# Eight sums of node features and first bias, moved ahead of the counting stage on POOL

## The edit

POOL does the eight sums in a row, as soon as `x` and the three bias vectors have landed, before its first wait for a bank. Before, it did one behind each of the first eight tail adds. The sums themselves, their operands and their semaphore are the same.

```diff
             pool.wait_ge(s_x, 16)
             pool.wait_ge(s_bias, 3 * 16)
+            for b in range(NB):
+                pool.tensor_tensor(xn[:, b, :], xn[:, b, :], b0_s, ALU.add).then_inc(xb_set, 1)
             for b in range(BANKS - 1):
                 pool.wait_ge(main_out, b + 2)
                 pool.wait_ge(tail_out, b + 1)
                 wide_to = min(SPAN, N - (b + 1) * WIDE)
                 d = slice((b + 1) * WIDE, (b + 1) * WIDE + wide_to)
                 pool.tensor_tensor(cnt[:, :, d], cnt[:, :, d], tails[:, b % 4, :, 0:wide_to], ALU.add).then_inc(tail_added, 1)
-                if b < NB:
-                    pool.tensor_tensor(xn[:, b, :], xn[:, b, :], b0_s, ALU.add).then_inc(xb_set, 1)
```

## What the kernel has to compute

```python
adj = zeros((n, n)).at[edge_index[0], edge_index[1]].set(1.0) + eye(n)
degree = adj.sum(axis=1, keepdims=True)
d_inv_sqrt = where(degree > 0, rsqrt(degree), 0.0)
out = (d_inv_sqrt * adj * d_inv_sqrt.T) @ (x @ weight) + bias
...
x = _layernorm(x + out, axis=-1)
```

## Baseline

| | |
|---|---|
| Median of three runs | 1042.64 us (1041.74 to 1043.2) |
| The profiled execution, its own time | 1044.15 us |
| Its span | 1042.5 us |
| POOL busy over the span | 407.5 us (39%) |
| DVE busy over the span | 779.9 us (75%) |
| PE busy over the span | 959.4 us (92%) |
| Node features `x` (2 MB), issued at 3.23 us | 16.7 us to landing |
| Last bias vector, issued at 11.34 us | 10.6 us to landing |
| First tail add on POOL | 37.74 us |
| Last tail add on POOL | 99.97 us |
| Mean DVE busy time of one count table, 48.0 to 60.2 us | 12.17 us / 15 = 811 ns |
| The same, 75.3 to 83.4 us | 7.95 us / 15 = 530 ns |

### Its profile

One profiled execution on the slowest core, in us unless ns is written; L12 is line 12 of the kernel. 1 busy time (PEld: TensorE's weight loads), 2 busy tenths in 40 slices (PEclk: granted clock), 3 DMA queues, 4 the chain that ended last, 5 costly groups with the idle time before them and its releaser, 6 DMA issues.

```text
span 1042.5 us, 17345 instructions
## 1 busy us (share of the span) xinstructions
PE 959.4 (92%) x4706; PEld 723.0 (69%) x4707; DVE 779.9 (75%) x1435; ACT 615.4 (59%) x969; POOL 407.5 (39%) x407
## 2 busy tenths in 40 slices
PE   6676997899899999999979999999989999998997
PEld 2333775567677777777766788888867777776886
DVE  4785955688889898889863696774348888898675
ACT  2366633788799888888814032334467777775410
POOL 1343101777777777777532222134000000062060
PEclk9776899899999999999989999999999999999999
DMA  7001433888988888888642000017853332204001
GB/s 282 2 2 74 202 132 94 260 275 265 292 273 276 261 253 258 266 259 253 191 183 102 1 1 1 1 64 296 265 142 77 85 82 62 62 1 162 2 31 50
DMA packets 62578, 152.11 MB, mean 146 GB/s; under 512 B 8240, under 2 KB 25392, under 8 KB 62256
## 3 DMA queue, kind: packets, MB, share of 16 engines
q1 hardware_dynamic: 41392, 82.08, 24.5%
q0 software_dynamic: 21120, 69.22, 21.5%
HBM read 130.30 MB, written 20.97 MB: 145 GB/s over the span
## 4 chain that ended last, share of the span: by engine, by line
PE 57%; POOL 19%; issue 9%; DVE 5%; ACT 4%; DMA 4%; SPq 1%; ACTq 0%; DVEq 0%; POOLq 0%
POOL arena L538 18%; PE ps L327 7%; PE ps L329 7%; PE ps L328 7%; PE ps L1115 6%; PE ps L1127 5%; PE ps L1148 5%; PE ps L1136 5%; PE ps L865 3%; DMA arena<-messages_dram,src_i 3%; PE ps L973 2%; PE ps L988 1%; PE ps L1226 1%; PE ps L1219 1%; DVE arena L1368 1%
## 5 line engine op out<-in xcount | busy, mean ns | idle before, releaser
L538 POOL DMA_INDIRECT arena<-messages_dram,src_i x264 | 254.7, 965 | 142.7 <-issue 140.5
L1503 DVE SCALAR_TENSOR_TENSOR msg_lo<-ps,msg_hi 128x1024 fp32r<-128x1024 f32 x132 | 161.4, 1222 | 10.8 <-ACT msg_hi L717 3.5
L708 ACT ACTIVATE ps<-arena 128x1024 f32<-128x1024 f32 x132 | 135.5, 1027 | 45.0 <-DMA arena<-messages_dram,src_i 32.5
L717 ACT ACTIVATE msg_hi<-ps 128x1024 fp32r<-128x1024 f32 x132 | 133.6, 1012 | 1.9 <-PE ps L973 1.8
L973 PE MATMUL ps<-w1e_hi,attr_hi 128*128 128x512 f32 x264 | 109.3, 414 | 21.6 <-ACT ps L708 19.1
L988 PE MATMUL ps<-msg_hi,oh_edge 128*128 128x512 f32 x264 | 105.0, 398 | 2.7 <-DVE msg_lo L1503 1.4
L973 PE MATMUL ps<-w1e_hi,attr_lo 128*128 128x512 f32 x264 | 104.4, 395 | 0.0
L973 PE MATMUL ps<-w1e_lo,attr_hi 128*128 128x512 f32 x264 | 104.1, 394 | 0.0
L988 PE MATMUL ps<-msg_lo,oh_edge 128*128 128x512 f32 x264 | 103.4, 392 | 0.0
L1620 DVE CUSTOM_DVE_ANT_0 arena<-ps,arena 128x1024 f32<-128x1024 f32 x64 | 78.1, 1221 | 25.1 <-PE ps L1127 18.7
L804 ACT ACTIVATE arena<-ps 128x512 f32<-128x512 f32 x128 | 69.5, 597 | 45.1 <-PE ps L1136 45.1
(11 more groups left out here) (303 smaller groups left out, 2008.8 us busy)
## 6 DMA issues: line engine op xcount, KB each, us to landing
arena<-in_attr_t_dram SPq DMA_DIRECT2D x132, 128.0 KB, 3.8
queries_keys_dram<-stage SPq DMA_DIRECT2D x16, 512.0 KB, 4.9
k_h<-queries_keys_dram SPq DMA_DIRECT2D x16, 512.0 KB, 7.0
arena<-messages_dram,src_i POOLq DMA_INDIRECT x264, 4.2
counts_dram<-arena SPq DMA_DIRECT2D x1, 4096.0 KB, 11.1
turned_counts_dram<-arena SPq DMA_DIRECT2D x8, 512.0 KB, 2.8
arena<-counts_dram SPq DMA_DIRECT2D x1, 4096.0 KB, 15.3
q_h<-queries_keys_dram SPq DMA_DIRECT2D x16, 256.0 KB, 5.1
```

What stands on the lines that cost most here:

```text
L538: pool.indirect_dma_start(out=gath[:, u, j * D:(j + 1) * D], out_offset=None, in_=p_dram, in_offset=bass.IndirectOffsetOnAxis(ap=src_i[:, ...
L708: act.activation(pair(u), gath[:, u % SLOTS, :], ACT.Copy).then_inc(seeded, 1)
L717: act.activation(msg_hi[:, u % PAIRS, :], pair(u), ACT.Relu).then_inc(hi_set, 1)
L1503: dve.scalar_tensor_tensor(msg_lo[:, u % PAIRS, :], pair(u), 0.0, msg_hi[:, u % PAIRS, :].bitcast(F32), ALU.max, ALU.subtract).then_inc(lo ...
```

## Measured

Change in run time: -0.51%.

The kernel after takes 1038.16 us (median of 10 runs, 1034.13 to 1039.28) against 1042.91 us of the kernel before, measured beside it. The ratio is 0.9949, with a 95% interval from 0.9941 to 0.9958: the change takes 4.75 us off, where 2.5 us had been forecast.

A forecast was written before the change was run, and what follows sets the result against it. The counting stage was taken as bound in turns by DVE's table builds, PE's blocks of `x @ weight` and SP's releases. 2.3 + 0.5 - 0.3 = 2.5 us off gave 1040.1 us, range 1037.4 to 1042.8 us.

The forecast's parts named there:

- this mechanism: Counting stage: a POOL sum of about 1.6 us beside DVE's tables seems to cost DVE over 1 us.
- A term too small by a wrong reading: Tables from 48.1 us, before PE's next block: about eight at 530 instead of 811 ns, 2.3 us off.
- The step that failed: Stretch from 62 us: tables could give up to 2.1 us, but chain mostly through SP's reads, so 0.5 us counted.
- The early place of the sums: From about 22 to 33.5 us: sums slow the first ten tables to perhaps 1 us, mostly just fitting; 0.3 us charged.
- The way to the other side: Early sums delay first tables 2 us at PE's first groups; SP and bank waits absorb later gain; about 1044.8 us.

## Afterwards

### Why the prediction was right in its direction and small in its size

- The main cause. The change is faster because POOL's sums read SBUF while DVE builds its count tables (one instruction each, with two inputs in SBUF), and PE waits for those tables. In the kernel before, a table beside a sum took 1.61 us and one with POOL idle 0.54 us; the mean was 811 ns from 48 us on and 673 ns from 62 us, and after the change 509 and 531 ns. When POOL did work of nearly equal length at the old places that only wrote SBUF, the tables stayed at 509 ns and the kernel took 1034.9 us; when it did additions there that read SBUF, the tables went back to 811 ns and the kernel to 1043.0 us, 1.0004 of before. The prediction named this mechanism. The Trainium skill, page "SBUF — State Buffer", section "Who interferes with whom", states that a DVE instruction with two SBUF inputs contends with a GpSimd instruction that reads SBUF, "not with one that only writes it"; the two runs agree with both halves, though no run changed the reading alone and kept the kind of instruction.
- A term too small by a wrong reading. Behind the block of `x @ weight` that PE starts at 41.5 us, DVE's tables are on the chain of waits up to PE's next block. The prediction said that they would give 2.3 us, as about eight tables at 530 in place of 811 ns. The way from the start of one block to the start of the next gave 3.40 us (14.39 to 10.99 us). The 6.55 us of the chain were six tables, not eight, so 1.09 us each: 811 ns is the mean over fifteen tables, most of which had no sum beside them. Six at 530 ns would have given 3.4 us. The trace says the same by sums: three of them ran beside these tables, and with these three put back seven tables took 7.03 in place of 3.82 us, 1.07 us for each sum, and the way took 14.47 us.
- The step that failed. The prediction counted 0.5 us for the next such way, from the block at 55.9 us to the one at 68.8 us, because the chain of waits before ran there through SP's reads of what each group needs. It gave 2.29 us (12.97 to 10.68 us), and with the sums that ran there put back it took 12.75 us, with the tables on its chain. SP did its reads at that time, but PE was waiting for tables, as its timeline of the kernel before has it (start, busy time, and in brackets the idle time in front with what ended it):

```profile
64.62 0.34 PE L897 MATMUL ps<-arena 128*128 128x128 bf16 x3 [1.20 <-DVE arena L1368]
65.39 0.50 PE L897 MATMUL ps<-arena 128*128 128x128 bf16 x3 [0.43 <-DVE arena L1368]
66.89 0.50 PE L897 MATMUL ps<-arena 128*128 128x128 bf16 x3 [1.00 <-DVE arena L1368]
67.61 1.43 PE L897 MATMUL ps<-arena 128*128 128x128 bf16 x9 [0.23 <-SPq L373]
```

  In the kernel after, one wait for DVE is left there:

```profile
60.38 0.97 PE L897 MATMUL ps<-arena 128*128 128x128 bf16 x6 [0.44 <-DVE arena L1368]
```

  The chain had followed only the last of the waits before, 0.23 us, and from there all of SP's reads back to 62.8 us; the 2.63 us of waits for DVE ahead of it (1.20 + 0.43 + 1.00) do not appear on it. They fell to 0.44 us, which is 2.19 of the 2.29 us. The prediction had the 2.1 us of the tables in hand and discounted them by the chain. Being off the chain was not slack here. It put the 2.1 us down to three sums; two ran beside those tables (62.20 and 64.47 us), at 1.07 us each.
- The early place of the sums was charged with 0.3 us and cost 0.0: PE's way from its last block of `x @ weight` ahead of the counting to the first one within it took 15.78 us before, 15.79 after, and 15.79 with the sums left out. The mechanism was as described, though three tables ran beside the sums, at 1.61 us each, where ten at perhaps 1 us had been expected; the slack covered it. The way to the other side, first groups late by 2 us, did not come.
- Not in the prediction: the granted clock and the spread of the start. The two stretches of counting behind the gains were 1.09 and 0.44 us longer in the profile after, with PE's block there at 6.20 us. In another execution of the same kernel they were 1.95 and 1.55 us shorter than that. The kernel's times after the change fall into two groups, 1033.2 to 1034.1 us (4 runs) and 1037.2 to 1039.5 us (12 runs), one execution of each was profiled, and these stretches make 3.5 of the 5.3 us between the two spans. PE's 24 matmuls ahead of the counting, which no edit touches, took from 11.94 to 13.50 us in the eight profiled executions. So the 4.75 us are what is left of the 5.69 us in the two ways above after such differences. That the median of 1038.16 us lies near the forecast of 1040.1 us is in part luck: an execution of the lower group, at about 1034 us, lies below the 1037.4 us that had been given as the lowest.
- That tail adds (POOL's small additions for ACT) held up behind the sums would cost time was ruled out: with them held up by work that only writes, ACT still waited 1.36 us for one (1.62 us before), and the kernel was no slower.

### What to carry to other kernels

Work on POOL that reads SBUF is not free beside a DVE instruction with two SBUF inputs, even when POOL is on no chain: compare the time of the same DVE instruction with POOL idle and busy, and put POOL's work where DVE has nothing urgent. To tell how much of a slower instruction reaches the end, add up the idle time of the engine that consumes its results, wait by wait; the chain of waits follows one of them and can pass by the rest. Price the tables that are on the path, one by one: a mean over a longer row mixes them with others (0.81 against 1.09 us here). Where the clock differs between executions, judge an edit of 2 us by the stretch that it acts on, not by the total.

### What was not expected of the hardware

- How one-sided the hold-up is. A sum on POOL grew only from 1.26 to about 1.58 us beside the tables, while a table grew from 0.54 to 1.61 us, about the length of a sum. In the kernel after, three tables and the last three sums ran in turn, each sum starting about 0.4 us ahead of a table. The small tail adds (128x128) hold a table up too: 0.80 us in place of 0.54 us.
- An iota of 128x1536 took 1.40 us and did not slow the tables (509 ns).
- TensorE's granted clock fell from its higher level (2.4 GHz, 1.00) to its lower one (1.2 GHz, 0.50) within each stretch of the counting stage in the first profile after, behind PE's part with small matmuls and waits, and rose again within the block of large matmuls. How late it rose differed between executions: block 6 took 6.20 us in one execution of the kernel after and 4.40 us in another, and block 7 5.20 and 3.65 us.
